# The input of an MLP kept as its rank-256 factors, and quantisation units of 1024 columns

## What was changed

The layer norm of h is (h - mean) times one factor per token, and h - mean is a product of factors: rank 128 from the embeddings (with the skip path) and rank 128 from y. The factor is positive, so it passes through the ReLU and, squared, through the square and the second matmul: it is applied where `down` is added to the residual. For each sequence and phase the kernel now forms C = B.W_fc (`project_x`, 12 matmuls), for the y part once per phase C_y = W_out.W_fc (`project_y`), and `up` multiplies C and C_y with the token factors (6 matmuls for each 128 hidden units). The bias part enters as the ReLU's bias. The mixer stage no longer normalises and transposes h; it transposes and splits the factor B. A quantisation unit has 1024 columns, and one unit takes two mixer steps or two pairs (16 tiles) of a phase. `up` runs two tiles ahead of `down`, across sequences, with two banks.

```diff
-UW = 2 * HALF
+UW = 2 * D
-ZR = 3
-Z_BANK = (0, 1, 6)
-SHRINK_SLOTS = ((0, 1), (2, 3), (4, 5), (6, 7, 8), (9, 10), (11, 12), (13, 14, 15), (16, 17))
+ZR = 2
+GR = HC
+BODY = 4
+TILES = BODY * HC
+FRONT = 2
+MLP_SLOTS = ((12, 13), (14,), (15,), (16,), (17,), (),
+             (0,), (1,), (2,), (3, 4), (5,), (6,), (7, 8), (9,), (10,), (11,))
+SELECT_AT, SCALE_AT, CLIP_AT, WEIGHTS_AT = 4, 5, 6, 10
...
+        Z_BANK = (0, 1)
+        O_BANK = 2
+        C_BANK, CY_BANK = 6, 7
+        MLP_W_BANK = (7, 6)
...
 # TensorE, mixer step
-                transpose_x(i, 0, front)
...
-                transpose_x(i, 1, front)
+                for e in range(2):
+                    transpose_rhs(p, e)
...
 # TensorE, MLP
+            def project_x(n, m, e, par):
+                pe.wait_ge(x_in[e], m * 16 + 16)
+                for k in range(KD):
+                    hi, lo = (x_sb[:, e, part, k * P:(k + 1) * P] for part in (4, 5))
+                    w_h, w_l = (fc_w[:, par, part, k].rearrange("p c n -> p (c n)") for part in range(2))
+                    pe.matmul(bank[C_BANK][:], hi, w_h, start=(k == 0), stop=False)
+                    pe.matmul(bank[C_BANK][:], hi, w_l, start=False, stop=False)
+                    last = pe.matmul(bank[C_BANK][:], lo, w_h, start=False, stop=(k == KD - 1))
+                last.then_inc(cx_ps, 1)
+            def up(n, e, c, par, ph, first, start=False):
...
+                for at, w in ((0, cx[:, e]), (2, cy[:, par])):
+                    hi, lo = w[:, 0, own], w[:, 1, own]
+                    pe.matmul(z, hi, x_sb[:, e, at, :], start=(at == 0), stop=False)
+                    pe.matmul(z, hi, x_sb[:, e, at + 1, :], start=False, stop=False)
+                    last = pe.matmul(z, lo, x_sb[:, e, at, :], start=False, stop=(at == 2))
+                last.then_inc(z_ps, 1)
...
+            def mlp_body(ph, i, u, last_body):
...
+                    for c in range(FRONT, HC):
+                        up(n, e, c, par, ph, False)
+                        if c == FRONT and more:
+                            if s == BODY - 1 and u is not None:
+                                pe.wait_ge(w_lo_ready, 2 * u + 2)
+                            project_x(n + 1, pair_next, 1 - e, ph_next % 2)
+                            if turn:
+                                project_y(ph_next % 2, ph_next)
+                        down(n, c - FRONT, par)
+                    for c in range(FRONT):
+                        if more:
+                            up(n + 1, 1 - e, c, ph_next % 2, ph_next, turn)
+                        if s == WEIGHTS_AT // HC and c == 0 and u is not None:
+                            pe_weights(pe, u, MLP_W_BANK)
+                        down(n, FRONT + c, par)
 # ScalarE, MLP body, tile j (t = FRONT + j)
+                    relu(n, t, 1 - par if turn else par)
+                    for s in slots[0:1]:
+                        act_shrink(act, unit, s)
+                    square(n, t)
+                    if j % HC == 0 and (more or j < TILES - HC):
+                        take_x(n + j // HC + 1, (j // HC + 1) % 2)
+                    for s in slots[1:]:
+                        act_shrink(act, unit, s)
 # VectorE, MLP body, tile j
+                        high_part(n, t)
+                    if quant and j == CLIP_AT:
+                        dve_clip(dve, u)
+                    for s in slots[0:1]:
+                        dve_shrink(dve, unit, s)
+                    if j % HC == 0 and (more or j < TILES - HC):
+                        low_of_x(n + j // HC + 1, (j // HC + 1) % 2)
+                    for s in slots[1:]:
+                        dve_shrink(dve, unit, s)
+                    if quant and j == SELECT_AT:
+                        dve_select(dve, u)
+                        if follow:
+                            dve_norm(dve, u + 1)
+                    if quant and j == WEIGHTS_AT:
+                        dve_bias(dve, u, 1 - par, i)
+                        dve_weights(dve, u, 1 - par, i, MLP_W_BANK)
+                    if j % HC == HC - 1:
+                        s = j // HC
+                        add_group(n + s, pair + s // 2, s % 2)
 # VectorE, residual
-                    dve.tensor_tensor(res[:, e, k, :], bank[2 + k][:], res[:, e, k, :], ALU.add).then_inc(o_added, 1)
+                    dve.scalar_tensor_tensor(out=r, in0=bank[O_BANK + k][:], scalar=res[:, e, KT * D + k:KT * D + k + 1], in1=r,
+                                             op0=ALU.mult, op1=ALU.add).then_inc(o_added, 1)
```

More of the change, by code:

```diff
@@ L236, in build @@
         acc_out = [sem("acc_out0"), sem("acc_out1")]
+        cx_ps = sem("cx_ps")
+        cx_hi = sem("cx_hi")
+        cx_lo = sem("cx_lo")
+        cy_ps = sem("cy_ps")
+        cy_hi = sem("cy_hi")
+        cy_lo = sem("cy_lo")
         z_ps = sem("z_ps")
@@ L249, in per_block, with tiled, load_unit, fc_slot @@
             return ap.unsqueeze(2).to_broadcast([P, NB, QB])
[L251 to L260, removed]
+        def tiled(ap):
+            return ap.rearrange("p (k n) -> p k n", n=P)
+        def load_unit(eng, to, u, landed):
+            for part, w in enumerate((w_fc, w_proj)):
+                eng.dma_start(to[:, part * D:(part + 1) * D].rearrange("p (a n) -> p a n", n=HALF),
+                              w[bass.ds(u * 2, 2), :, :].rearrange("a p n -> p a n")).then_inc(landed, 16)
+        def fc_slot(par, part, c):
+            return fc_w[:, par, part, :, bass.ds(c, 1), :].rearrange("p k a n -> p k (a n)")
+        def pj_slot(par, part, c):
+            return pj_w[:, par, part, bass.ds(c, 1), :].rearrange("p a n -> p (a n)")
+        def tile_at(j):
+            s, q = divmod(j, HC)
+            c = (q + FRONT) % HC
+            return s + (q + FRONT) // HC, c
         def act_round(act, u, s):
@@ L368, in pool_keep, with dve_bias, dve_weights @@
[L368 to L372, removed]
+        def dve_bias(dve, u, par, c):
+            dve.wait_ge(w_bias_ready, u + 1)
+            dve.tensor_reduce(c_bias[:, par, bass.ds(c, 1)], w_bias[:], AX, ALU.add).then_inc(c_bias_ready, 1)
+        def dve_weights(dve, u, par, c, banks):
+            dve.wait_ge(w_hi_ready, 2 * u + 1)
+            dve.tensor_tensor(fc_slot(par, 1, c), tiled(bank[banks[0]][:]), fc_slot(par, 0, c), ALU.subtract).then_inc(w_lo_ready, 1)
+            dve.wait_ge(w_hi_ready, 2 * u + 2)
+            dve.tensor_tensor(pj_slot(par, 1, c), bank[banks[1]][:], pj_slot(par, 0, c), ALU.subtract).then_inc(w_lo_ready, 1)
@@ L374, in pool_scale, with pool_multiply @@
         def pool_scale(pool, u):
             pool.wait_ge(scale_ready, u + 1)
+            pool.wait_ge(w_raw_in, u * 32 + 32)
             pool.tensor_tensor(blocks(w_scaled[:]), blocks(w_raw[:]), per_block(qs[:, 7, :]), ALU.mult).then_inc(w_scaled_ready, 1)
[L379 to L384, removed]
+        def pool_multiply(pool, u):
+            pool.wait_ge(clip_ready, u + 1)
+            pool.tensor_tensor(blocks(w_clip[:]), blocks(w_scaled[:]), per_block(qs[:, 6, :]), ALU.mult).then_inc(deq_step, 1)
@@ new lines, in pool_change, with pool_weight, pool_bias @@
+        def pool_change(pool, u):
+            pool.wait_ge(deq_step, u * 2 + 1)
+            pool.tensor_tensor(w_clip[:], w_clip[:], w_raw[:], ALU.subtract).then_inc(deq_step, 1)
+        def pool_weight(pool, u):
+            pool.wait_ge(deq_step, u * 2 + 2)
+            pool.tensor_tensor(w_q[:], w_raw[:], w_clip[:], ALU.add).then_inc(w_q_ready, 1)
+        def pool_bias(pool, u):
+            pool.wait_ge(w_q_ready, u + 1)
+            pool.tensor_tensor(w_bias[:], w_q[:, 0:D], bias_c[:], ALU.mult).then_inc(w_bias_ready, 1)
@@ L386, in build, with pe_weights @@
+        def pe_weights(pe, u, banks):
+            pe.wait_ge(w_q_ready, u + 1)
+            for part in range(2):
+                for k in range(KD):
+                    at = part * D + k * P
+                    last = pe.transpose(bank[banks[part]][:, k * P:(k + 1) * P], w_q[:, at:at + P], ident[:])
+                last.then_inc(w_t_ps, 1)
         block = ctx.enter_context(nc.Block())
@@ L464, in _ @@
         def _(pool):
+            pool.memset(q_max[:], QMAX)
+            for s in range(NS):
+                pool.memset(neg_top[:, s:s + 1], -QMAX * SHRINKS[s])
+                pool.memset(shrink_val[:, s:s + 1], SHRINKS[s]).then_inc(pool_const, 1)
             pool.memset(ident[:], 0.0).then_inc(pool_pro, 1)
@@ new lines, in mixer_step, with low_part @@
+                if more:
+                    gather(p + 2, 1)
+                    pool.wait_ge(swap_ps, p + 2)
+                    pool.wait_ge(scaled_ready, 2 * p + 4)
+                    take_embeddings(p + 2)
+            with pool.Fori(0, HC - 1) as i:
+                for h in range(2):
+                    mixer_step(i * 2 + h, i, h, True, True)
+            mixer_step(PAIRS - 2, HC - 1, 0, True, False)
+            mixer_step(PAIRS - 1, HC - 1, 1, False, False)
+            def low_part(n, t, j):
```

(230 more changed lines are left out.)

701 lines of the change are left out of this document (301 added, 400 removed).

## The computation

```python
def _L0_tok_ref(sequence, weight):                 # 16 sequences of 512 tokens
    embs = weight[sequence]                        # 512 x 64 each
    return einsum('bsd,btd->bst', embs, embs) / sqrt(64)      # rank 64, 512 x 512
# _L0_attn_ref(x): u = layernorm(x) * gamma + beta; delta, b, c = split(u @ W_in + b_in)   (3 x 128)
#   alpha = sigmoid(delta); h_t = (1 - alpha) * h_(t-1) + alpha * b; y = h * tanh(c)
#   return y @ W_out + b_out + x @ W_skip + b_skip            # y: 512 x 128
# _L0_ffn_ref(x): wq(w) = per block of 64 inputs, 5-bit symmetric, best of 16 shrunken scales
#   h = maximum(x @ wq(w_fc).T, 0);  return (h * h) @ wq(w_proj).T       # 512 -> 2048 -> 512
h = _L0_tok_ref(x, L0_tok_weight)
h = h + _L0_attn_ref(_layernorm(h), ...)
h = h + _L0_ffn_ref(_layernorm(h), L0_ffn_w_fc, L0_ffn_w_proj)
```

## Baseline

| | |
|---|---|
| time, median of 3 runs | 1843.23 us (1842.74 to 1843.65) |
| profiled execution: its time, its span | 1843.22 us, 1841.0 us |
| TensorE busy | 1689.2 us (92%) |
| VectorE busy | 1355.9 us (74%) |
| ScalarE busy | 1117.4 us (61%) |
| GpSimd busy | 848.0 us (46%) |
| first instruction of `up` | 487.1 us from the span's start |
| chain of waits, share of the span | PE 64%, DVE 13%, issue 10%, ACT 7%, POOL 6% |

### Its profile

The page is one execution under the profiler, slowest core; times in us unless marked ns, Lnnn a source line. Parts: engine busy times, 40 slices in busy tenths (PEclk is TensorE's granted clock), DMA queues, the critical chain, the costliest instruction groups (busy, mean ns, idle before and its releaser), DMA issues.

```text
span 1841.0 us, 25008 instructions
## 1 busy us (share of the span) xinstructions
PE 1689.2 (92%) x7436; PEld 813.4 (44%) x7436; DVE 1355.9 (74%) x2374; ACT 1117.4 (61%) x1873; POOL 848.0 (46%) x828
## 2 busy tenths in 40 slices
PE   5866668677899999999999999999999999999998
PEld 3434434343344444444444444444444444444443
DVE  3787778878888998999989889999999861121121
ACT  1677776777777767666677777676666752222222
POOL 6666686665644444444444444444444432222222
PEclk9888888888899999999999999999999999999999
DMA  2112212122144344434443443444444434334432
GB/s 75 55 57 94 103 71 85 57 94 97 52 158 156 142 157 155 177 149 161 154 159 142 160 153 142 160 156 171 152 161 156 156 137 160 137 144 157 172 143 91
DMA packets 50887, 242.03 MB, mean 131 GB/s; under 512 B 6192, under 2 KB 14896, under 8 KB 25008
## 3 DMA queue, kind: packets, MB, share of 16 engines
q1 hardware_dynamic: 39888, 231.53, 33.4%
q10 hardware_dynamic: 8928, 8.13, 1.5%
q0 software_dynamic: 2048, 2.10, 0.6%
HBM read 143.17 MB, written 98.57 MB: 131 GB/s over the span
## 4 chain that ended last, share of the span: by engine, by line
PE 64%; DVE 13%; issue 10%; ACT 7%; POOL 6%; DVEq 0%; ACTq 0%; DMA 0%; POOLq 0%
PE bank L785 11%; PE bank L786 11%; PE bank L790 10%; PE bank L771 8%; PE bank L770 8%; PE bank L772 8%; DVE res L1097 3%; ACT q_left L268 2%; DVE g_hi L1109 2%; DVE q_dif L318 2%; PE bank L673 1%; POOL emb_next L493 1%; DVE qs L307 1%; PE bank L709 1%; PE bank L708 1%
## 5 line engine op out<-in xcount | busy, mean ns | idle before, releaser
L598 POOL TENSOR_TENSOR g_lo<-mix,g_hi 128x512 bf16<-128x512 f32 x256 | 360.7, 1409 | 680.9 <-DVE g_hi L1109 680.9
L318 DVE SCALAR_TENSOR_TENSOR q_dif<-q_left,w_norm 128x512 f32<-128x512 uint8 x512 | 414.7, 815 | 68.2 <-ACT q_left L268 45.5
L273 ACT ACTIVATE q_dif<-q_dif,neg_top 128x512 f32<-128x512 f32 x512 | 365.6, 714 | 104.7 <-DVE q_dif L318 103.0
L268 ACT ACTIVATE q_left<-w_norm,q_max 128x512 uint8<-128x512 f32 x512 | 359.6, 708 | 80.3 <-DVE w_norm L310 80.3
L950 ACT ACTIVATE mix<-bank 128x512 f32<-128x512 f32 x256 | 149.4, 583 | 420.6 <-PE bank L772 420.4
L770 PE MATMUL bank<-xt,w_hi 128*128 128x512 bf16 x1024 | 389.3, 380 | 2.5 <-DVE xt L1036 2.5
L785 PE MATMUL bank<-w_hi,g_hi 128*128 128x512 bf16 x1024 | 388.4, 379 | 3.0 <-DVE g_hi L1109 0.4
L771 PE MATMUL bank<-xt,w_hi 128*128 128x512 bf16 x1024 | 389.1, 380 | 0.0
L772 PE MATMUL bank<-xt,w_lo 128*128 128x512 bf16 x1024 | 389.1, 380 | 0.0
L786 PE MATMUL bank<-w_lo,g_hi 128*128 128x512 bf16 x1024 | 388.1, 379 | 0.0
L323 DVE TENSOR_REDUCE err<-q_dif 128x8 f32<-128x512 f32 x512 | 343.2, 675 | 0.0
(11 more groups left out here) (135 smaller groups left out, 1657.3 us busy)
## 6 DMA issues: line engine op xcount, KB each, us to landing
acc_dram<-res SPq DMA_DIRECT2D x62, 1024.0 KB, 3.9
xt<-xt_dram SPq DMA_DIRECT2D x62, 1024.0 KB, 5.8
res<-acc_dram SPq DMA_DIRECT2D x62, 1024.0 KB, 4.8
xt_dram<-xt SPq DMA_DIRECT2D x16, 1024.0 KB, 3.9
out<-res SPq DMA_DIRECT2D x16, 1024.0 KB, 4.3
w_next<-w_fc ACTq DMA_DIRECT2D x31, 128.0 KB, 2.0
w_next<-w_proj ACTq DMA_DIRECT2D x31, 128.0 KB, 2.2
wc<-w_skip SPq DMA_DIRECT2D x1, 1024.0 KB, 7.0
```

Of the source, the lines that this page charges most:

```text
L268: act.activation(q_left[:, s % RING, :], w_norm[:], ACT.Relu, bias=q_max[:, 0:1], scale=-1.0 / SHRINKS[s]).then_inc(q_rounded, 1)
L273: act.activation(q_dif[:, s % RING, :], q_dif[:, s % RING, :], ACT.Square, bias=neg_top[:, s:s + 1]).then_inc(q_sq_ready, 1)
L318: dve.scalar_tensor_tensor(out=q_dif[:, s % RING, :], in0=q_left[:, s % RING, :], scalar=SHRINKS[s], in1=w_norm[:], op0=ALU.mult, op1=ALU. ...
L598: pool.tensor_tensor(g_lo[:, k % ZR, :], act_g[:, k % ZR, :], g_hi[:, k % ZR, :], ALU.subtract).then_inc(g_lo_ready, 1)
```

## Measured

New time over old: 0.9717, so faster.

| | before | after |
|---|---|---|
| time, median | 1843.12 us (1842.74 to 1843.65) | 1791.03 us (1790.75 to 1791.31) |
| ratio | | 0.9717, 95% interval 0.9700 to 0.9734 |
| span of the profiled execution | 1841.0 us | 1788.8 us |
| mixer stage, to the first MLP matmul | 487.1 us | 462.5 us |
| three phases with a search | 1012.5 us | 1018.8 us |

The stage rows come from the start times of the first `up` and the weight transposes (before) and of `project_y` (after); the marks are not the same instruction, so the rows hold to some 3 us. The change made the kernel faster by 2.8%, where 7.8% was forecast. The three phases, forecast to become 74 us shorter, became 6.3 us longer; all that was won lies in the mixer stage (24.6 us) and the last phase (33.9 us).

The account below looks back on a forecast made before the run. The prediction took TensorE to bound the MLP stretch, with VectorE almost level after the change. From 1843 us it subtracted 74 (three search phases), 38 (last phase) and 30 (mixer stage), about 1700 us, range 1655 to 1750.

Parts of the forecast that it names:

- The three phases, forecast to become 74 us shorter: MLP phases with a search: 39 us a pair expected, 24 x 3.1 = 74 us saved in all three.
- TensorE needs 37.2 us a pair in place of 42.1: MLP stretch: 96 matmuls per sequence and phase become 84, so a pair needs about 173 instructions, 37.2 us instead of 42.1.
- VectorE stays near 35 to 36 us a pair: MLP phases with a search: wider search instructions save VectorE little, leaving it at 35 to 36 us, almost level with TensorE.
- Stalls of 1 to 2 us in half of the sequences, since the adds stand behind a longer search step: MLP phases with a search: TensorE waits for banks while adds stand behind search steps, making a pair 39 us.
- The last phase gives 38 us, the mixer stage 30: Last phase: about 180 of 1551 instructions go, 38 us saved; mixer: transposes, normalisation and splits shrink, 30 us saved.
- The sum, 1700 us: Whole kernel: 1843 less 74, 38 and 30 us gives about 1700 us, range 1655 to 1750.
- The slower case: Three search phases: uneven VectorE search work holds TensorE up 9 us every sequence, 46 us a pair, about 1865 us; slower 0.03.

## Review

### Why the prediction was wrong

The main cause: the change moves ScalarE's square of each MLP tile behind the first search step of that tile, and with VectorE's own order this closes a chain between the two engines that sets the pace of the three phases with a search. VectorE's difference of the search step (1.22 us) releases ScalarE's square of that difference (about 1.05), then come the rounding at the next scale (1.04) and, queued behind both, the tile's own square (0.6), which releases VectorE's high part of the tile (0.35), behind which the next difference stands. That is 4.3 us for a tile with one search step, which by itself is less than the 4.65 us that TensorE needs (37.2 / 8). What costs are the tiles with more work in the round: in the trace, four of a group of 16, with a second step, the clip or the low part of C, took 6.9 to 7.9 us each, where they take 4.3 to 5.5 with the square put back. No lighter tile made up for them: four sequences (16 tiles) took 85 us, 5.3 a tile, with no engine full, where 76 are enough with the square put back. With the square put back ahead of the search step, and nothing else, the kernel took 1684.2 us instead of 1791.0; with the order left on ScalarE and VectorE's difference put ahead of the high part, 1701.0; the late square alone made the kernel before 161 us slower.

- The chain is a matter of the in-order queues. In the changed kernel's trace the ReLU of a tile is ready at 816.80 us and its square, which needs nothing else, starts at 819.68, after two search instructions, although ScalarE stood idle until 817.59. The Trainium skill says in "TensorE: Matmul & The Clock Gate" (section "Architectural detail: the array is 16× 32×32, not 1× 128×128") that the queues of ScalarE and VectorE are strictly first in, first out; the trace agrees, with these 2.88 us.
- "TensorE needs 37.2 us a pair in place of 42.1": right. With the square put back, a pair takes 303.9 / 8 = 38.0 us at full clock; the changed kernel took 42.4.
- "VectorE stays near 35 to 36 us a pair": right in kind, even a little high. In the changed kernel it was busy 646.3 of 830 us, which is 33.0 us of each 42.4 us pair, and with the square put back 34.9 of 38.0. Busy time was not the limit; the prediction compared two sums of busy time and did not follow the dependences between the two queues in a circle.
- "Stalls of 1 to 2 us in half of the sequences, since the adds stand behind a longer search step": the step that failed, in size and in mechanism. The loss against TensorE's own need was 42.4 - 37.2 = 5.2 us a pair, not 1.8, and it came from the closed chain, not from the adds. TensorE did wait for the adds (41.6 us in 830), but the wait was a symptom: with the adds ahead of the search step the kernel took 1835.9 us, slower by 45, as 2.64 us of adds then lay in the chain: a tile with them took 6.97 us, 4.33 and the adds.
- A wait that the prediction did not name, for the low part of the new weights before the projection (30.9 us in 830), was a symptom too: taken away by an earlier place of the weights, it left 1795.3 us, and the wait for the adds grew from 41.6 to 77.6 us.
- "The last phase gives 38 us, the mixer stage 30": 33.9 and 24.6, the right kind and somewhat too high. In the mixer stage VectorE did not become lighter, as was forecast: over the whole stage it was busy 383.9 us, 371.2 before, while TensorE fell from 345.1 to 312.6 us and ScalarE from 326.8 to 287.9. What each part of that stage's new work costs was not separated.
- The sum, 1700 us, is near what the kernel does once the chain is open (1684.2 and 1701.0), in part by luck: with the square put back the three phases gave 101 us instead of 74, and the other two stages 59 instead of 68. The slower case was named with another cause, selection and normalisation in one tile of VectorE. That tile is as long with the square put back (8.3 us, against 8.2 in the changed kernel) and the pair still takes 38.0 us, so it is not the cause. The working of that case also slips: 9 us in every sequence would make about 55 us a pair, and 46 us goes with 9 us a pair. The measured 42.4 lies between 46 and the forecast 39.

That TensorE's clock fell to 0.95 in these phases followed from the waits: with the square put back it was 1.00.

### What to carry to other kernels

When two engines exchange results in both directions and each works off its own queue in order, follow one item round: from A's instruction through all that stands before the answer on B, back to A's next one. Add up the rounds of light and heavy tiles: if their mean is longer than the time a tile has on the limiting engine, the round sets the pace, however idle both are; open it by moving the short instruction that others wait for ahead of the long ones, on either engine. A wait that disappears without a gain in time, and turns up elsewhere, says that the pace is set at another place; and an equal idle time in several tiles (here 1.65 us) can be the mark of such a round.

### What the runs showed of the hardware

TensorE's clock after a wait, in the changed kernel (start us, us, instruction):

```profile
863.82 0.59 PE L849 MATMUL bank<-pj_w,g_hi 128*128 128x512 bf16 x1 [2.98 <-DVE res L1273]
864.20 0.63 PE L850 MATMUL bank<-pj_w,g_hi 128*128 128x512 bf16 x1
...
867.07 0.38 PE L853 MATMUL bank<-pj_w,g_lo 128*128 128x512 bf16 x1
```

After 2.98 us of idle time the matmuls start 0.43 us apart, at a granted clock of 0.50 from 863.8 to 866.8 us, the lower level of 1.2 GHz. From 867.1 us on they start 0.215 us apart again, at a granted clock of 1.00, which is 2.4 GHz. So this wait cost more than its own length.

GpSimd's subtraction for the low part changes with what VectorE does beside it. The changed kernel at 520 to 1350 us, then at 1500 to 1780 us, without a search:

```profile
L639 POOL TENSOR_TENSOR g_lo<-mix,g_hi 128x512 bf16<-128x512 f32 x154 | 289.6, 1881 | 438.2 <-DVE g_hi L1266 438.2
```

```profile
L639 POOL TENSOR_TENSOR g_lo<-mix,g_hi 128x512 bf16<-128x512 f32 x62 | 71.6, 1155 | 208.1 <-DVE g_hi L1266 208.1
```

1881 ns with the search, 1155 without; with VectorE's difference ahead of the high part, no longer right behind it, the mean was 1447 ns. The Trainium skill's "SBUF — State Buffer" (section "SBUF: two separate sides") says that VectorE and GpSimd take a shared port pair as an exclusive lock when VectorE has two inputs from SBUF, as this difference has, and the GpSimd instruction reads SBUF, as this subtraction does. The three means fit that, but no run here took the lock apart from the search. The slower subtraction did not set the time: with the square put back its mean was 1865 ns, nearly the same, and the kernel took 107 us less.
